# Maxima across partitions through transposes, weights prepared at the end of the layers, and last rows finished on VectorE

**Trace summary.** How to read it: one execution, slowest core, us unless ns; L and a number is a source line. 1 busy time by engine, 2 the same in 40 slices (tenths; PEclk the granted TensorE clock), 3 DMA queues, 4 the chain that set the end, 5 groups by cost and what they waited for, 6 DMA issues and landing times. The chain is left out here.

```text
span 2853.7 us, 118072 instructions
## 1 busy us (share of the span) xinstructions
PE 2599.3 (91%) x44224; PEld 2380.4 (83%) x44224; DVE 2051.7 (72%) x6871; ACT 1923.1 (67%) x5044; POOL 1620.8 (57%) x2677
## 2 busy tenths in 40 slices
PE   7999999978888888869999999999999999999956
PEld 5777777767777777759999999999999999999955
DVE  7999899834444444447777777777777888888868
ACT  4667666734444444448888887778787778888734
POOL 6777777600000000027888885666666677777755
PEclk9999999999999999979999999999999999999989
DMA  3111111000000000020000011100000100000003
GB/s 93 45 37 37 37 37 46 14 11 13 13 13 13 13 13 12 12 79 27 28 24 26 28 35 44 33 7 9 9 9 10 33 28 9 7 9 9 8 8 110
DMA packets 110838, 74.60 MB, mean 26 GB/s; under 512 B 51504, under 2 KB 109360, under 8 KB 110512
## 3 DMA queue, kind: packets, MB, share of 16 engines
q1 hardware_dynamic: 96800, 61.03, 7.4%
q10 hardware_dynamic: 13968, 12.72, 1.6%
HBM read 51.68 MB, written 22.02 MB: 26 GB/s over the span
## 5 line engine op out<-in xcount | busy, mean ns | idle before, releaser
L1633 PE MATMUL g_H<-g_hT_upper,g_w_upper 128*128 128x256 f32 x1536 | 461.3, 300 | 0.2
L1633 PE MATMUL g_H<-g_hT_upper,g_w_rest 128*128 128x256 f32 x1536 | 434.9, 283 | 0.0
L1633 PE MATMUL g_H<-g_hT_rest,g_w_upper 128*128 128x256 f32 x1536 | 434.6, 283 | 0.0
L1661 PE MATMUL g_F<-g_w_upper,g_act_upper 128*128 128x256 f32 x1408 | 410.2, 291 | 8.1 <-DVE g_act_rest L1401 5.0
L1186 ACT ACTIVATE g_act_raw<-g_H,g_small 128x256 f32<-128x256 f32 x768 | 318.9, 470 | 125.1 <-PE g_H L1633 123.9
L758 POOL COPY l_xt<-seq 128x64 f32 x256 | 60.5, 236 | 599.8 <-PE l_O L769 596.1
L1661 PE MATMUL g_F<-g_w_upper,g_act_rest 128*128 128x256 f32 x1408 | 395.7, 281 | 0.0
L1661 PE MATMUL g_F<-g_w_rest,g_act_upper 128*128 128x256 f32 x1408 | 395.3, 281 | 0.0
L330 ACT ACTIVATE a_probs<-a_S,a_nmax 128x256 f32<-128x256 f32 x512 | 236.6, 481 | 107.2 <-DVE a_nmax L428 84.5
L797 ACT ACTIVATE l_ic<-l_G 128x128 f32<-128x128 f32 x256 | 71.1, 278 | 342.2 <-PE l_G L769 342.2
L1401 DVE TENSOR_TENSOR g_act_rest<-g_act_raw,g_act_upper 128x512 fp32r<-128x512 f32 x352 | 268.2, 763 | 45.8 <-ACT g_act_upper L1191 40.2
(11 more groups left out here) (223 smaller groups left out, 8161.8 us busy)
## 6 DMA issues: line engine op xcount, KB each, us to landing
gmask<-masks ACTq DMA_DIRECT2D x97, 128.0 KB, 2.0
x<-in_x_dram SPq DMA_DIRECT2D x32, 256.0 KB, 3.1
a_adj<-in_adj_dram SPq DMA_DIRECT2D x32, 256.0 KB, 2.8
hidden<-l_hs SPq DMA_DIRECT2D x512, 16.0 KB, 1.4
seq<-hidden SPq DMA_DIRECT2D x32, 256.0 KB, 2.7
out_dram<-q_res SPq DMA_DIRECT2D x32, 256.0 KB, 2.1
masks<-gmask SPq DMA_DIRECT2D x32, 128.0 KB, 1.7
g_w_raw<-in_L_gnn_W_dram SPq DMA_DIRECT2D x6, 512.0 KB, 3.9
```

What stands on the lines that cost most here:

```text
L1633: last = pe.matmul(hidden_bank[m // 2][:, m % 2 * N:(m % 2 + 1) * N], w[:, c, m * P:(m + 1) * P], x[:, c, :], start=(c == 0 and k == 0), s ...
L1661: last = pe.matmul(ff_bank[:, it * D:(it + 1) * D], x[:, m, it * P:(it + 1) * P], w[:, m, :], start=(m == 0 and it == 0 and k == 0), stop= ...
```

**Starting point.**

- median of three runs (lowest, highest): 2856.69 us (2855.84, 2857.5)
- the profiled execution: its own time, its span: 2855.47 us, 2853.7 us
- busy share TensorE, VectorE, ScalarE, GpSimd: 91%, 72%, 67%, 57%
- mean granted TensorE clock: 0.987
- busy tenths of TensorE in the last two of 40 slices: 5 and 6
- busy tenths of VectorE in the last two slices: 6 and 8
- busy tenths of GpSimd in the last two slices: 5 and 5

**Task.**

```python
            x = layernorm(h + ff, g2[l], beta2[l])     # end of each graph layer
...
x = x + _L1_gnn_ref(_layernorm(x), adj, ...)
...
        x2d = x.reshape(-1, K)                         # x here is _layernorm(x)
        x_amax = jnp.max(jnp.abs(x2d))
        x_scale = FP8_MAX / jnp.maximum(x_amax, 1e-12)
        x_fp8 = jnp.clip(x2d * x_scale, -FP8_MAX, FP8_MAX).astype(jnp.float8_e4m3fn)
        w_amax = jnp.max(jnp.abs(weight))
        w_scale = FP8_MAX / jnp.maximum(w_amax, 1e-12)
        w_fp8 = jnp.clip(weight.T * w_scale, -FP8_MAX, FP8_MAX).astype(jnp.float8_e4m3fn)
        res = jnp.matmul(x_fp8.astype(jnp.float32), w_fp8.astype(jnp.float32).T)
        out = res * (1.0 / x_scale * (1.0 / w_scale))
...
x = x + _L1_ffn_ref(_layernorm(x), L1_ffn_weight)
```

**Patch.** At the end of the layers, the scale, shift and residual addition of the last graph move from GpSimd to VectorE (`finish`). There too, the weight's maximum is taken, spread over the partitions by two TensorE transposes with a reduction of one row between them, and the weight is scaled and clipped (`weight_most`, `weight_scale`). At the head of the last stage, only the maximum of the activations is left; it goes through two transposes instead of `partition_all_reduce`. Two of the four passes that round the weight stay on VectorE, between the steps of the scale, and the last two go to GpSimd; TensorE waits for them only before its first product.

```diff
...
 MASKED = -1e30
+STEP = float(2 ** 20)
+LEAST = 1.5 * 2 ** 14
+EXPONENT, HALF = 0x7F800000, 0x00400000
+U32, U16 = mybir.dt.uint32, mybir.dt.uint16
 GATES = 4
...
-        small, used = sb("small", [P, 112]), []
+        small, used = sb("small", [P, 116]), []
...
         probs, probsT = sb("probs", [P, NT, N]), sb("probsT", [P, NT, N])
+        weight = t.aw
+        wmost, wscale, wrow = tiny(1), tiny(1), tiny(1)
         total, rtotal = tiny(NT), tiny(NT)
...
         aside_out, aside_in = sem("aside_out"), sem("aside_in")
+        wmost_done, wrow_ps, wrow_done, wtop_ps, wmath_done = (
+            sem(n) for n in ("wmost_done", "wrow_ps", "wrow_done", "wtop_ps", "wmath_done"))
         half_ps, w2_half_in, w2_upper_done, w2_done = (sem(n) for n in ("half_ps", "w2_half_in", "w2_upper_done", "w2_done"))
...
                     rsqrt_extra(B + past[1])
-                    scale(*at)
-                    move(*at)
-                    leave(at[1])
                     rsqrt_extra(B + at[1])
...
+
+                def finish(l, b):
+
+                    n = l * B + b
+                    dve.wait_ge(norm2_done, n + 1)
+                    dve.wait_ge(finish_in, (l + 1) * FINISH_IN)
+                    for it in range(NT):
+                        last = dve.tensor_tensor(t.nodes[:, b, it, :], r2[:, it, :], g2_row[:, :], ALU.mult)
+                    last.then_inc(scaled_done, 1)
+                    dve.wait_ge(scaled_done, n + 1)
+                    for it in range(NT):
+                        last = dve.tensor_tensor(t.nodes[:, b, it, :], t.nodes[:, b, it, :], beta2_row[:, :], ALU.add)
+                    last.then_inc(nodes_done, 1)
+                    dve.wait_ge(nodes_done, n + 1)
+                    dve.wait_ge(aside_in, 16)
+                    dve.wait_ge(extra_x, B + b)
+                    dve.tensor_tensor(t.x[:, b, :, :], t.x[:, b, :, :], t.nodes[:, b, :, :], ALU.add).then_inc(extra_x, 1)
+
+                def weight_most():
+                    dve.wait_ge(t.ffn_weight_in, 16)
+                    dve.tensor_reduce(wmost[:, :], weight[:, :, :], AX.XY, ALU.max, apply_absolute_value=True).then_inc(wmost_done, 1)
+
+                def weight_scale():
+
+                    dve.wait_ge(wrow_ps, 1)
+                    dve.tensor_reduce(wrow[0:1, :], turn_bank[0:1, 0:P], AX.X, ALU.max).then_inc(wrow_done, 1)
+                    dve.wait_ge(wtop_ps, 1)
+                    dve.tensor_scalar(wmost[:, :], turn_bank[:, P:P + 1], 1e-12, None, ALU.max).then_inc(wmath_done, 1)
+                    dve.wait_ge(wmath_done, 1)
+                    dve.reciprocal(wscale[:, :], wmost[:, :]).then_inc(wmath_done, 1)
+                    dve.wait_ge(wmath_done, 2)
+                    dve.tensor_scalar(wscale[:, :], wscale[:, :], FP8_MAX, None, ALU.mult).then_inc(wmath_done, 1)
+                    dve.wait_ge(wmath_done, 3)
+                    dve.reciprocal(t.rscale_w[:, :], wscale[:, :])
+                    dve.tensor_scalar(weight[:, :, :], weight[:, :, :], wscale[:, :], FP8_MAX, ALU.mult, ALU.min).then_inc(wmath_done, 1)
+                    dve.wait_ge(wmath_done, 4)
+                    dve.tensor_scalar(weight[:, :, :], weight[:, :, :], -FP8_MAX, None, ALU.max)
...
                     moments2(*at)
+                    weight_most()
                     most_left(B + past[1] - 1, past[1] - 1)
                     moments_extra(B + past[1], past[1])
+                    finish(*at)
+                    dve.wait_ge(extra_nb, B + at[1])
+                    moments_extra(B + at[1], at[1])
+                    weight_scale()
                     most_left(B + past[1], past[1])
-                    moments_extra(B + at[1], at[1])
                     most_left(B + at[1], at[1])
...
-                walk(pe, start, body, lambda past, at: None)
+                def end(past, at):
+                    pe.wait_ge(wmost_done, 1)
+                    pe.transpose(turn_bank[0:1, 0:P], wmost[:, :], t.ident[:, :]).then_inc(wrow_ps, 1)
+                    pe.wait_ge(wrow_done, 1)
+                    pe.transpose(turn_bank[:, P:P + 1], wrow[0:1, :].broadcast_to((1, P)), t.ident[0:1, 0:1]).then_inc(wtop_ps, 1)
+
+                walk(pe, start, body, end)
...
-    STEP = float(2 ** 20)
-    LEAST = 1.5 * 2 ** 14
-    EXPONENT, HALF = 0x7F800000, 0x00400000
-    U32, U16 = mybir.dt.uint32, mybir.dt.uint16
     with ExitStack() as ctx:
...
-        weight = t.aw
+        weight, wq = t.aw, sb("wq", [P, KC, D], BF16)
         wstep, wsum = (sb(n, [P, KC, D]) for n in ("wstep", "wsum"))
-        wq = sb("wq", [P, KC, D], BF16)
         minus_ident, zero = sb("minus_ident", [P, P], BF16), sb("zero", [P, 1])
-        most, tops = sb("most", [P, 2]), sb("tops", [P, 2])
-        floor, inv, scale, rscale, oscale = (sb(n, [P, 2]) for n in ("floor", "inv", "scale", "rscale", "oscale"))
+        most, row = sb("most", [P, 1]), sb("row", [P, 1])
+        floor, inv, scale, rscale, oscale = (sb(n, [P, 1]) for n in ("floor", "inv", "scale", "rscale", "oscale"))
         val, total = ([sb(f"{n}{i}", [P, NT, D]) for i in range(2)] for n in ("val", "total"))
...
-        most_done, tops_done, math_done, wq_done, wchain, ident_done, zero_done = (
-            sem(n) for n in ("most_done", "tops_done", "math_done", "wq_done", "wchain", "ident_done", "zero_done"))
+        most_done, row_ps, row_done, top_ps, math_done, ident_done, zero_done, wstep_done, wq_done = (
+            sem(n) for n in ("most_done", "row_ps", "row_done", "top_ps", "math_done", "ident_done", "zero_done", "wstep_done",
+                             "wq_done"))
         (val_done, power_done, step_done, sum_done, turned_ps, turned_done, out_ps, product_done, res_done,
...
                 pool.memset(zero[:, :], 0.0).then_inc(zero_done, 1)
-                pool.wait_ge(most_done, 2)
-                pool.partition_all_reduce(tops[:, :], most[:, :], P, bass.bass_isa.ReduceOp.max).then_inc(tops_done, 1)
+                pool.wait_ge(wstep_done, 2)
+                pool.tensor_tensor(wsum[:, :, :], weight[:, :, :], wstep[:, :, :], ALU.add).then_inc(wq_done, 1)
+                pool.wait_ge(wq_done, 1)
+                pool.tensor_tensor(wq[:, :, :], wsum[:, :, :], wstep[:, :, :], ALU.subtract).then_inc(wq_done, 1)
                 with pool.Fori(0, G) as g:
...
                     pe.wait_ge(product_done[i], g)
+                    pe.wait_ge(wq_done, 2)
                     for it in range(NT):
...
+                pe.wait_ge(most_done, 1)
+                pe.transpose(out_bank[0][0:1, 0:P], most[:, :], t.ident[:, :]).then_inc(row_ps, 1)
+                pe.wait_ge(row_done, 1)
+                pe.transpose(out_bank[0][:, P:P + 1], row[0:1, :].broadcast_to((1, P)), t.ident[0:1, 0:1]).then_inc(top_ps, 1)
                 pe.wait_ge(ident_done, 1)
-                pe.wait_ge(wq_done, 1)
                 staggered(pe, subtract, multiply)
...
-                dve.tensor_reduce(most[:, 0:1], t.mosts[:, :], AX.X, ALU.max).then_inc(most_done, 1)
-                dve.wait_ge(t.ffn_weight_in, 16)
-                dve.tensor_reduce(most[:, 1:2], weight[:, :, :], AX.XY, ALU.max, apply_absolute_value=True).then_inc(most_done, 1)
+                dve.tensor_reduce(most[:, :], t.mosts[:, :], AX.X, ALU.max).then_inc(most_done, 1)
                 dve.tensor_scalar(minus_ident[:, :], t.ident[:, :], -1.0, None, ALU.mult).then_inc(ident_done, 1)
-
-                dve.wait_ge(tops_done, 1)
-                dve.tensor_scalar(floor[:, :], tops[:, :], 1e-12, None, ALU.max).then_inc(math_done, 1)
+                dve.tensor_scalar(wstep[:, :, :].bitcast(U32), weight[:, :, :].bitcast(U32), EXPONENT, HALF,
+                                  ALU.bitwise_and, ALU.bitwise_or).then_inc(wstep_done, 1)
+                dve.wait_ge(row_ps, 1)
+                dve.tensor_reduce(row[0:1, :], out_bank[0][0:1, 0:P], AX.X, ALU.max).then_inc(row_done, 1)
+                dve.wait_ge(wstep_done, 1)
+                dve.tensor_scalar(wstep[:, :, :], wstep[:, :, :], STEP, LEAST, ALU.mult, ALU.max).then_inc(wstep_done, 1)
+                dve.wait_ge(top_ps, 1)
+                dve.tensor_scalar(floor[:, :], out_bank[0][:, P:P + 1], 1e-12, None, ALU.max).then_inc(math_done, 1)
                 dve.wait_ge(math_done, 1)
...
                 dve.wait_ge(math_done, 4)
-                dve.tensor_tensor(oscale[:, 0:1], rscale[:, 0:1], rscale[:, 1:2], ALU.mult).then_inc(math_done, 1)
-                dve.wait_ge(math_done, 5)
-
-
-                dve.tensor_scalar(weight[:, :, :], weight[:, :, :], scale[:, 1:2], FP8_MAX, ALU.mult, ALU.min).then_inc(wchain, 1)
-                dve.wait_ge(wchain, 1)
-                dve.tensor_scalar(weight[:, :, :], weight[:, :, :], -FP8_MAX, None, ALU.max).then_inc(wchain, 1)
-                dve.wait_ge(wchain, 2)
-                dve.tensor_scalar(wstep[:, :, :].bitcast(U32), weight[:, :, :].bitcast(U32), EXPONENT, HALF,
```

(9 more changed lines are left out.)

**Effect.** The kernel needs nearly the same time, 0.36% less.

The kernel took 2846.99 us (median of six runs, 2843.53 to 2849.21) against 2857.10 us for the kernel before in the same comparison (six runs, 2854.93 to 2859.24): a ratio of 0.9964, 95% interval 0.9951 to 0.9976, so 7 to 14 us less. The profiled execution has a span of 2845.4 us, against 2853.7.

A forecast was written before the change was run, and what follows sets the result against it. In some 25 us where the layers end and the last stage begins, TensorE is idle and a chain of small steps sets the time. Savings 2.0 + 7.1 + 1.3 = 10.4, from 2856.7 to 2846.2 us; range 2842 to 2850.5.

The forecast's parts named there:

- the end of the layers: Last graph's rows: VectorE finishes them 2.7 us earlier than GpSimd, the weight's scaling gives about 0.7 back; net 2.0 us.
- the head: From first maximum to first quantising operation: 10.2 us, 5.06 of them waiting for the reduction, become some 3.1; net 7.1.
- the loop: Last stage after the head: without the reduction GpSimd's early jam goes; only 1.3 us counted, as VectorE catches up most.
- partition reduction on GpSimd: Head of the last stage: 5.06 us of waiting for this cross-partition reduction, to be replaced by transposes and a one-row reduction.
- The cost on the way back: Loop: GpSimd's first result started at 2775.83 with input ready at 2768.5, taken as switching back from the reduction; 1.3 us.
- the weight's two additions on GpSimd: Last stage: the weight's last two additions run on GpSimd in time for the first product, which needs the first transposes anyway.
- scaling the weight ahead of the last maxima: End of the layers: the weight's scaling, put before the last maxima, gives about 0.7 us of the gain back.
- The way to a slower kernel: Long layers: added instructions shift their code and cost some 16 us in all, giving 2863 us; chance of slower 0.03.

**Why the prediction was right, and which of its terms were off.**

Three stretches are spoken of here: the end of the layers (from the last graph's second aggregation on VectorE to the last maximum over its rows), the head of the last stage (from VectorE's first maximum to its first quantising pair) and the loop (from there to the end). The forecast was 2846.2 us (range 2842 to 2850.5), as 2.0 us saved at the end of the layers, 7.1 in the head and 1.3 in the loop, 10.4 in all; 2856.7 less 10.4 is 2846.3, a slip of a tenth. Measured were 2846.99 us against 2857.10, and in the two traces 2.56, 7.68 and 0.65 us, together 10.9. The direction and the main mechanism were right. Each term was off by half a microsecond to two thirds, and these errors largely cancelled, so that a forecast within 1 us of the time is in part luck.

**The main cause is the partition reduction on GpSimd.** Its record is 0.37 us long, but VectorE waited 5.06 us for it. With two transposes in its place put alone into the kernel before, the head fell from 10.22 to 6.11 us and the kernel took 2851.75 us against 2860.28. With the change in full but the reduction kept for the activations, head and loop together were 6.1 us longer. So the prediction was right to take this wait as the largest part of the gain. The wait is not the time of reducing: when the kernel before reduced twice in a row, the second reduction started 0.47 us after the start of the first, and the head grew by 0.6 us only. The Trainium skill (GPSIMD Engine Reference, section 2.1, Instruction dispatch) says that the first call of a freshly loaded GpSimd kernel costs about 6 us which no instruction of the profile shows; the traces agree in size, with 5.5 to 6.1 us of idle time put down to issue before the first reduction, though none shows the loading itself.

**The cost on the way back was read rightly from one line; its price was not the same in each execution.** The prediction took the late start of GpSimd's first residual addition, 7.3 us after its input, as the switch back from the reduction. It was 7.4 us late again when a spare reduction, whose result nobody reads, was put into the changed kernel behind the weight's additions, and 0.28 us late with the transposes alone. When the reduction was followed by the weight's addition and not by the loop, it was the addition that started 7.1 us late. So the delay belongs to the next ordinary operation of GpSimd, whichever it is. The prediction gave 1.3 us for it, since VectorE makes up most of it in later turns. Against the trace of before that was about right: with the transposes alone the loop was 1.43 us shorter (92.27 for 93.70). But two other kernels that kept the reduction, one with only the last rows moved and one that reduced twice, had loops of 95.50 and 95.45 us, 3.2 us longer than 92.27, and the spare reduction made the changed kernel's loop 4.5 us longer. What the prediction left out is TensorE. It waits 3.5 to 4.1 us while GpSimd stands still, and in three of the four traces with a late first residual in the loop its granted clock then read 0.50 to 0.57 over 4 us (0.50 is 1.2 GHz). In the trace of before, after a wait of 3.5 us, the clock stayed at 1.00 and fell to 0.83 and 0.74 only in the 8 us from 2788. Why it falls at once in one execution and later in another was not settled, and neither was what the clock alone costs.

**The loop's net gain was 0.65 us for 1.3.** The step that failed is that the weight's two additions on GpSimd would cost nothing, since they are ready in time for the first product. They are ready in time, but they ran beside VectorE's last scale operation and its first quantising pair, which took 0.56 and 1.88 us; with the additions back on VectorE the two took 0.16 and 0.88 us, the loop 92.08 us for 93.05, and head plus loop 95.55 us against 95.59. By the Trainium skill (SBUF — State Buffer, "SBUF: two separate sides") GpSimd and a VectorE operation that is in a two-port mode, or that has two inputs in SBUF, exclude each other for a whole instruction. The trace agrees: the scale operation ended at 2752.43 us, right behind GpSimd's first addition at 2752.41, and the pair took 1.0 us more beside GpSimd's second addition of 1.45 us; that the pair runs in such a mode no run shows. The 0.65 us are also those of one trace: against the loops of 95.45 and 95.50 us the changed kernel's 93.05 is 2.4 us shorter.

**The layers' end was under-estimated: 2.56 us for 2.0.** The prediction had VectorE finish the last rows 2.7 us earlier than GpSimd had, and that was right: counted from the last graph's second aggregation, the statistics started after 5.5 us with the change and after 8.3 us before. Wrong was that scaling the weight ahead of the last maxima would give 0.7 us back. With the last rows moved and the weight left alone, VectorE waited 2.11 us for ScalarE's normalisation just there, and the stretch took 10.08 us against 10.22 with the weight in it: the weight's scaling gave back 0.14.

**The head was under-estimated: 7.68 us for 7.1.** It took 2.54 us where 3.1 were counted for a maximum, a reduction of one row, two transposes and five tiny operations: 1.28 us from the first maximum to the first use of the result, and 1.26 for what follows. Of the 7.68, the transposes make 4.1 (10.22 to 6.11) and the weight's passes taken out of the head 3.6 (6.11 to 2.54); the loop gave 0.8 of the latter back (92.27 to 93.05). By these stretches the 10.9 us are 5.5 for the reduction, 2.8 for the weight and 2.6 for the end of the layers.

**The way to a slower kernel** was that the added instructions would slow the long layers, by some 16 us; no run shows such a cost. The start of the last second aggregation, before which the change alters nothing but the layout of code and buffers, lay between 2736.67 and 2743.31 us in eight traces. With the change in full it was 2739.27; in three kernels that differ from it only in the last stage, 2737.18, 2737.60 and 2738.72; in the kernel before and three near to it, 2736.67, 2737.55, 2740.89 and 2743.31. No lasting shift is to be seen, but this scatter of up to 6.6 us is as large as most single parts, which is why the parts are compared by stretches and not by spans.

**What to carry to other kernels.**

A partition reduction on GpSimd between ordinary operations has two prices that its own record does not show, here 5.5 to 6.1 us before it and 7.1 to 7.8 us before the next ordinary operation. Look for long "issue" idle times on GpSimd on both sides of such an operation. A small maximum across partitions can go through two transposes and a one-row reduction instead, which took 1.3 us here from the first maximum to the use of the result. An operation put behind a stage is free only if it falls into a wait (the weight's scaling, which cost 0.14 us) and holds nothing up on another engine: the weight's two additions, 1.4 us on VectorE, brought nothing on GpSimd, since VectorE's operations beside them took longer by as much. Count stretches from an operation of their own when the gain looked for is smaller than the scatter of what comes before.

**What the runs showed of the hardware that was not expected.**

- The way back from the reduction is dearer than the way to it: 7.1 to 7.8 us (five traces) against 5.5 to 6.1, and the delay runs from when the next ordinary operation is due. In the trace of before GpSimd was free from 2755.72 to 2768.51, 12.8 us, and was still 7.3 us late after that; with no free time between, it was 7.1 us late. So the free time was not used to switch back.
- The same pause of one engine can cost different amounts, and the clock of another goes with it. With the first residual 7.2 to 7.8 us late, the loop took 93.70, 95.45, 95.50 and 97.51 us in four kernels. In the last, after 4.1 us without work, TensorE's granted clock was 0.50 over the next 4 us, and the twelve transposing matmuls of a graph took 2.3 us, against 1.3 to 1.4 us at the full clock. The length of the wait does not decide it: after 3.5 us without work the clock was 0.50 in one trace and 1.00 in another.
